# The last two iterations of a software-pipelined attention stage, written out as one ending

### Which function is being tuned?

```python
x = x + tanh(g_xattn[0]) * attention(layernorm(x), ctx, ctx, wq, wk, wv, wo)      # 16 heads
x = x + tanh(g_ffn[0]) * ffn(layernorm(x))          # relu(fc(x) + low rank)^2, then proj
y = layernorm(x)
D = sqrt(max(|ctx|^2 + |y|^2 - 2 * ctx @ y.T, 0))   # 256 x 256 distances of each batch
# dynamic time warping over D, back along the path, then the last feed-forward block
```

### What was edited?

On four engines, iterations 32 and 33 are replaced by one `ending(z, y)` with z = 31 and y = 30 (GpSimd's is written in place); iteration 33 returns at once. SyncE is as before. Three operations of batch 30 write other banks, and `proj` waits for each pair of blocks instead of for three pairs at once.

```diff
+        END_TURN_Y, END_HALF, END_PRODUCTS = s1[0], s1[1], s2[0]
+        def turn_y_bank(b):
+            return END_TURN_Y if at(b, NB - 2) else B_TURN_Y
+        def half_bank(b):
+            return END_HALF if at(b, NB - 2) else B_LOW
+        def products_bank(b):
+            return END_PRODUCTS if at(b, NB - 2) else B_PRODUCTS
...
             def proj(b, t):
                 if t == 0:
-                    w("sq_low", 4 * b.n + 3, 4 * NB)
                     w("x_low", b.n + 5), w("max_split", b.n + 3)
                 for f in range(FT):
-                    if t == 0 and f == FT - 2:
-                        w("sq_low", 4 * (b.n + 1), 4 * NB)
+                    if t == 0 and f % 2 == 0:
+                        w("sq_low", 4 * b.n + f // 2 + 1, 4 * NB)
...
             def low_rank(b):
-                w("x1_res", b.n + 1), w("low_low", b.n), w("half_cp", b.n)
+                w("x1_res", b.n + 1), w("low_low", b.n), w("half_cp", b.n - at(b, NB - 1))
...
             def fc(b, k):
-                    w("dist", b.n), w("vw_cp", b.n + 3)
+                    w("dist", b.n - at(b, NB - 1)), w("vw_cp", b.n + 3)
+                    if at(b, NB - 1):
+                        w("x2_res", b.n)
                 elif k == 1:
-                    w("low_low", b.n + 1), w("half_cp", b.n)
+                    w("low_low", b.n + 1), w("half_cp", b.n - at(b, NB - 1))
...
+            def ending(z, y):                      # TensorE
+                turn_on(z), out_proj(z)
+                proj(y, 0), proj(y, 1)
+                turn_xh2(z), low_rank(z)
+                fc(z, 0), fc(z, 1)
+                turn_y(y)
+                fc(z, 2), fc(z, 3)
+                proj(z, 0), proj(z, 1)
+                turn_half(y), products(y)
+                turn_y(z), turn_half(z), products(z)
+
             def iteration(i):
+                if at(i, NB):
+                    return ending(z, y)
+                if at(i, NB + 1):
+                    return
...
+            def ending(z, y):                      # ScalarE
+                square(y, 3)
+                onT_copy(z)
+                ctx_squares(z), products_high(z)
+                xh2_copy(z), low_copy(z)
+                for k in range(4):
+                    relu(z, k), square(z, k)
+                yT_copy(y), half_copy(y), distance(y)
+                yT_copy(z), half_copy(z), distance(z)
...
+            def ending(i, z, y):                   # VectorE
+                made = norms(i, 0)
+                low_squares(y, 3)
+                on_low(z)
+                residual1(z)
+                variances(2, made, z)
+                w("ln_rstd", made + 1, 2 * NB + 5)
+                ln2(z)
+                low_half(z)
+                residual2(y)
+                low_rank_half(z)
+                variances(1, made + 1, y)
+                w("ln_rstd", made + 2, 2 * NB + 5)
+                ln3(y)
+                for k in range(4):
+                    low_squares(z, k)
+                y_low(y)
+                residual2(z)
+                variances(1, made + 2, z)
+                w("ln_rstd", made + 3, 2 * NB + 5)
+                ln3(z)
+                y_low(z)
...
             def iteration(i):                      # GpSimd
+                if at(i, NB):
+                    x1_rstd(i, z), products_low(z)
+                    rstd(i)
+                    squares(z)
+                    halves(y)
+                    return
```

More of the change, by code:

```diff
@@ L519, in turn_y @@
                 w("x1_res", b.n + 2)
-                transposes(B_TURN_Y, yn).then_inc(e["y_t"], 1)
+                transposes(turn_y_bank(b), yn).then_inc(e["y_t"], 1)
             def turn_xh2(b):
@@ L528, in turn_half @@
                 w("halves", b.n + 1), w("x1_res", b.n + 2), w("y_low", b.n + 1), w("low_low", b.n + 1)
-                pe.transpose(B_LOW[:, 0, 0:P], hpart[:].rearrange("p t r -> p (t r)"), ident[:])\
+                pe.transpose(half_bank(b)[:, 0, 0:P], hpart[:].rearrange("p t r -> p (t r)"), ident[:])\
                     .then_inc(e["half_t"], 1)
@@ L534, in products @@
                 w("vw_cp", b.n + 4)
+                bank = products_bank(b)
                 for t in range(T):
@@ L537, in products @@
                         block = slice(t * P, t * P + P)
-                        pe.matmul(B_PRODUCTS[:, t, :], cD[b.p][0][:, c, block], yT[1][:, c, :], start=(c == 0), stop=False)
-                        pe.matmul(B_PRODUCTS[:, t, :], cD[b.p][1][:, c, block], yT[0][:, c, :], start=False, stop=False)
-                        pe.matmul(B_PRODUCTS[:, t, :], cD[b.p][0][:, c, block], yT[0][:, c, :], start=False, stop=False)
+                        pe.matmul(bank[:, t, :], cD[b.p][0][:, c, block], yT[1][:, c, :], start=(c == 0), stop=False)
+                        pe.matmul(bank[:, t, :], cD[b.p][1][:, c, block], yT[0][:, c, :], start=False, stop=False)
+                        pe.matmul(bank[:, t, :], cD[b.p][0][:, c, block], yT[0][:, c, :], start=False, stop=False)
                     if t == 0:
                         w("half_cp", b.n + 1)
-                    last = pe.matmul(B_PRODUCTS[:, t, :], ones[:], hrows[:], start=False, stop=True)
+                    last = pe.matmul(bank[:, t, :], ones[:], hrows[:], start=False, stop=True)
                 last.then_inc(e["ab_mm"], 1)
@@ L748, in yT_copy @@
                 w("y_t", b.n + 1), w("ab_mm", b.n)
-                act.activation(yT[0][:], B_TURN_Y[:], ACT.Copy).then_inc(e["yT_cp"], 1)
+                act.activation(yT[0][:], turn_y_bank(b)[:], ACT.Copy).then_inc(e["yT_cp"], 1)
             def xh2_copy(b):
@@ L762, in half_copy @@
                     rows = slice(32 * t, 32 * t + 32)
-                    last = act.activation(hrows[rows, t * P:t * P + P], B_LOW[rows, 0, 0:P], ACT.Copy)
+                    last = act.activation(hrows[rows, t * P:t * P + P], half_bank(b)[rows, 0, 0:P], ACT.Copy)
                 last.then_inc(e["half_cp"], 1)
@@ L791, in distance @@
                 for t in range(T):
-                    last = act.activation(dd[:, t, :], B_PRODUCTS[:, t, :], ACT.Relu, bias=aa[b.p][:, t:t + 1], scale=-2.0)
+                    last = act.activation(dd[:, t, :], products_bank(b)[:, t, :], ACT.Relu, bias=aa[b.p][:, t:t + 1], scale=-2.0)
                 last.then_inc(e["dist"], 1)
+            def ending(z, y):
[7 more added lines that the diff above has]
+                yT_copy(z), half_copy(z), distance(z)
             def iteration(i):
                 s, a, ct, z, y = i.off(1), i.off(2), i.off(3), i.off(-1), i.off(-2)
+                if at(i, NB):
+                    return ending(z, y)
+                if at(i, NB + 1):
+                    return
                 if there(a):
@@ L960, in y_low @@
                 w("yT_cp", b.n + 1)
-                v.tensor_tensor(yT[1][:], B_TURN_Y[:], yT[0][:], ALU.subtract).then_inc(e["y_low"], 1)
+                v.tensor_tensor(yT[1][:], turn_y_bank(b)[:], yT[0][:], ALU.subtract).then_inc(e["y_low"], 1)
             def x_stats(b):
@@ L1044, in normalise, with variances @@
                     .then_inc(e["normed"], 1)
+            def variances(slot, made, b):
+                if slot == 1:
+                    w("halves", b.n)
+                aggregate(slot, slot + 1)
+                c = slice(T * slot, T * slot + T)
+                w("ln_rstd", made, 2 * NB + 5)
+                v.tensor_scalar(ln_v[:, c], ln_mv[:, c, 1], EPS, None, ALU.add).then_inc(e["ln_var"], 1)
+            def ending(i, z, y):
[20 more added lines that the diff above has]
+                y_low(z)
             def iteration(i):
                 s, a, nx, z, y = i.off(1), i.off(2), i.off(3), i.off(-1), i.off(-2)
+                if at(i, NB):
+                    return ending(i, z, y)
+                if at(i, NB + 1):
+                    return
                 if there(a):
@@ L1155, in rstd @@
                 c = slice(T * slots[0], T * (slots[-1] + 1))
-                w("ln_var", norms(i, 1), 2 * NB + 5)
+                w("ln_var", norms(i, 2 if at(i, NB) else 1), 2 * NB + 5)
                 w("ln1", i.n + 3), w("ln3", i.n - 2)
@@ L1160, in x1_rstd @@
             def x1_rstd(i, b):
-                w("ln_var", norms(i, 2), 2 * NB + 5), w("ln2", b.n)
+                w("ln_var", norms(i, 1 if at(i, NB) else 2), 2 * NB + 5), w("ln2", b.n)
                 c = slice(2 * T, 3 * T)
```

### Where does the old version spend its time?

The page is one execution under the profiler, slowest core; times in us unless marked ns, Lnnn a source line. Parts: engine busy times, 40 slices in busy tenths (PEclk is TensorE's granted clock), DMA queues, the critical chain, the costliest instruction groups (busy, mean ns, idle before and its releaser), DMA issues. The chain is left out here.

```text
span 1764.6 us, 37315 instructions
## 1 busy us (share of the span) xinstructions
PE 1340.7 (76%) x11430; PEld 1068.1 (61%) x11461; DVE 1496.3 (85%) x4194; ACT 1138.9 (65%) x2399; POOL 639.5 (36%) x1094
## 2 busy tenths in 40 slices
PE   4799999999999999999999962323321005888996
PEld 3578888888888988888898752000000003666664
DVE  6778888888888888888888745999998998999995
ACT  3567777777777777777777642433334004999997
POOL 3333343434334343433433223000000004777885
PEclk8999999999999999999999996555555557999999
DMA  6454544545454454545444212222210003232221
GB/s 178 118 148 120 158 129 135 148 117 154 119 156 129 135 149 118 155 120 152 129 141 129 75 25 84 52 61 60 61 32 3 0 0 102 75 95 90 90 85 43
DMA packets 322941, 179.55 MB, mean 102 GB/s; under 512 B 93793, under 2 KB 318193, under 8 KB 322802
## 3 DMA queue, kind: packets, MB, share of 16 engines
q1 hardware_dynamic: 322802, 178.07, 36.1%
HBM read 122.91 MB, written 50.33 MB: 98 GB/s over the span
## 5 line engine op out<-in xcount | busy, mean ns | idle before, releaser
L1033 DVE TENSOR_REDUCE nmax<-s 128x2 f32<-128x512 f32 x512 | 328.2, 684 | 7.2 <-PE s L467 3.6
L740 ACT ACTIVATE pts<-s 128x512 f32<-128x512 f32 x512 | 278.6, 603 | 47.8 <-PE s L484 47.7
L1147 POOL TENSOR_TENSOR r<-rl 128x512 f32<-128x512 f32 x128 | 133.4, 1042 | 190.5 <-DVE r2l L1002 108.5
L467 PE MATMUL s<-kst,qst 96*128 96x256 bf16 x1024 | 163.6, 275 | 17.8 <-DMA qst<-q_parts_dram 9.8
L484 PE MATMUL s<-qst,kst 128*128 128x256 bf16 x1024 | 157.5, 275 | 5.9 <-ACT pts L740 5.0
L1425 PE MATMUL gate<-diag,one 128*128 128x512 f16 x35 | 21.3, 608 | 171.7 <-DVE left L1516 171.7
L567 PE MATMUL wb<-x2l,wfcT 128*128 128x256 f32 x512 | 143.6, 302 | 0.7 <-ACT dd L792 0.7
L770 ACT ACTIVATE rl<-wb,fscl 128x256 f32<-128x256 f32 x256 | 109.6, 492 | 46.1 <-PE wb L571 46.1
L568 PE MATMUL wb<-x2h,wfcT 128*128 128x256 f32 x512 | 132.7, 281 | 0.0
L433 PE MATMUL wb<-wprT,r2l 128*128 128x256 f32 x512 | 129.6, 292 | 2.8 <-DVE r2l L1002 2.8
L1541 DVE SCALAR_TENSOR_TENSOR hop<-iota,path,steps 32x256 f32<-32x256 f32 x255 | 120.7, 473 | 12.3 <-DMA steps<-step 3.4
(11 more groups left out here) (304 smaller groups left out, 4548.4 us busy)
## 6 DMA issues: line engine op xcount, KB each, us to landing
kst<-k_parts_dram SPq DMA_DIRECT2D x384, 64.0 KB, 2.6
qst<-q_parts_dram SPq DMA_DIRECT2D x384, 64.0 KB, 2.4
k_parts_dram<-kp SPq DMA_DIRECT2D x32, 384.0 KB, 5.3
q_parts_dram<-qp SPq DMA_DIRECT2D x32, 384.0 KB, 3.1
xin<-in_x_dram SPq DMA_DIRECT2D x32, 256.0 KB, 3.1
cT_raw<-in_ctx_T_dram SPq DMA_DIRECT2D x32, 256.0 KB, 5.6
xres<-in_x_dram SPq DMA_DIRECT2D x32, 256.0 KB, 4.6
cin<-in_ctx_dram SPq DMA_DIRECT2D x32, 256.0 KB, 4.8
```

What stands on the lines that cost most here:

```text
L467: last = pe.matmul(s1[h % 2][:, t, :], qst[b.p][0:MAXROW, h, t * P:t * P + P], kst[b.p][0:MAXROW, h, :], start=True, stop=True)
L740: act.activation(pt[h % (2 * HPG)], s2[h % 2][:], ACT.Exp).then_inc(e["expd"], 1)
L1033: v.tensor_reduce(nmax[:, T * h:T * h + T], s1[h % 2][:], AX.X, ALU.max, negate=True)\
L1147: pool.tensor_tensor(r2[:], rl[:, k % 2], rl[:, k % 2], ALU.mult)\
```

### What were the times without the change?

| | us |
|---|---|
| time, median of 3 (lowest, highest) | 1768.37 (1765.04, 1771.04) |
| the profiled execution, its own time | 1766.41 |
| its span | 1764.6 |
| busy in the span: PE, DVE, ACT, POOL | 1340.7, 1496.3, 1138.9, 639.5 |

### What happened to the run time?

Run time stayed within half a per cent, down by 0.30%.

| | before | after |
|---|---|---|
| median of 13 runs, us (lowest, highest) | 1768.92 (1765.04, 1771.70) | 1763.06 (1760.88, 1765.64) |
| ratio after : before, 95% interval | | 0.9970 [0.9962, 0.9977] |
| span of the profiled execution, us | 1764.6 | 1760.6 |

The change makes the kernel 5.9 us faster, 0.33%. Busy times hardly move (PE 1344.8, DVE 1497.1, ACT 1139.1, POOL 638.5 us): the work is the same, and its order has changed. PE alone is up by 4.1 us.

The account below looks back on a forecast made before the run. Where the change acts, no engine is full: the time is one dependent chain on four engines. 6.4 us won up to low_rank_half, less 0.2 lost in the last proj, gives about 6.2: 1762 us, range 1757.5 to 1766.

Parts of the forecast that it names:

- residual1 4.9 us earlier: Last batch's residual1 on VectorE: with out_proj ahead of batch 30's proj, it can start at about 1039.35 instead of 1044.24.
- low_rank_half 6.4 us earlier: Last batch's low_rank_half: starts near 1048.5 instead of 1054.94, with batch 30's residual2 (0.69 + 0.69 + 0.75 us) before it.
- the norm would stay at its length: Last batch, residual1 to the end of ln2: stays at 4.6 us, as the same GpSimd subtraction runs beside it.
- TensorE has room: Up to the last low square: nothing new is slower, turn_y sits between fc 1 and fc 2; squares keep 1.91 us per group.
- The last proj gives back 0.2 us: Behind the last low square: 20 of 32 matmuls left, with a cold clock 3.9 us at 0.21 each, against 3.7 before.
- Batch 30's products fit into the last batch's residual and norm: Near attention's end: the other batch's products, about 3 us, fit into the 4.4 us of the last batch's residual and norm.
- The tail from residual2 to the last distance stays: Last batch's end, residual2 to distance, 1069.01 to 1079.52 before: claimed to stay unchanged.
- The next stage moves with the last store: After attention's end: the next stage starts behind the last store and moves with it.
- The way to a slower kernel: TensorE's gaps keep the clock low throughout: some 86 matmuls cost 0.09 us more each, 7.7 us; 1770 us; chance of slower 0.04.

### Why the kernel became faster, and where the forecast held

The forecast was 1762 us, a gain of 6.2 from a sum of terms, and the kernel took 1763.06 us against 1768.92, a gain of 5.9. The direction and the size held. One step inside the sum missed, one held by luck, and a saving that the sum did not have made up for half of what was missed.

**The main cause.** Attention's end is one dependent chain through the last batch (31), and work of the batch before it (30) stood in that chain twice. In the new order the last batch's out_proj, residual and norm come before batch 30's proj, residual and norm, and batch 30's transposes and distance products no longer stand ahead of the last batch's feed-forward: the transposes go between its fc matmuls, the products behind its proj. The last distance comes 5.82 us earlier, counted like all marks here from the last write of attention's normalised output, and that is the kernel's gain. Only both halves together win. With the products late but the front in the old order the last distance came 0.83 us earlier than before (kernel 1767.51 us, no measurable gain), as residual1 stayed at 9.17 us, where it is at 4.34 with both. With the front early but the products in the old place the last distance came 2.24 us later (kernel 1771.15 us), as the normed rows, early now, waited for batch 30's transposes; 1.2 us of this are out_proj at half clock in that execution, and the order accounts for the rest.

**residual1 4.9 us earlier: held.** Measured 4.83.

**low_rank_half 6.4 us earlier, though batch 30's residual2 now stands before it: held.** Measured 6.63. That the norm would stay at its length held as well: the norm's last step takes 1.68 us, as it took 1.67 before, beside GpSimd's 1.28 us subtraction, while the same operation for batch 30 with GpSimd idle takes 0.73. In the Trainium skill, "SBUF — State Buffer", section "Who interferes with whom", VectorE's tensor_scalar can contend with GpSimd for a shared pair of ports; the two durations agree.

**"TensorE has room", and so nothing new is slower up to the last low square: this step failed.** The clock's cost for fc was put at nothing. fc 0 and fc 1 ran at the lower clock (granted 0.50), at 0.21 us per matmul instead of the 0.12 of before; between the end of batch 30's proj and fc TensorE had idled 0.95, 1.52 and 0.65 us. From low_rank_half to the last low square it took 10.69 us instead of 9.66: the first relu's gain was 5.97 us and no longer 6.63, the low squares came 2.13, 2.06 and 1.91 us apart instead of 1.91 each, and the last one's gain was 5.60 us instead of 6.4. With extra matmuls in the gaps fc ran at 1.00, and the same stretch took 9.65 us (that kernel: 1760.82 us). This is one profiled execution, against five with the same late products and no extra matmuls, in which fc 0 started at half clock.

**The last proj gives back 0.2 us: the number held (0.30), its working did not.** The forecast took the 3.7 us behind the last low square as mostly at the lower clock. The 0.70 that it read was the mean of a window that began 1.9 us earlier: of these 3.7 us only 1.5 were at 0.50, and 2.2 at 1.00. After the change it put all 20 remaining matmuls at 0.21 us, which makes 4.2 us and not its 3.9. In fact six of the 20 ran at the full clock and 13 at half, and it took 4.02 us against 3.72. Had all 20 been at half clock, six or seven more matmuls at 0.09 us each would have made it about 0.9 us worse instead of 0.30 (an estimate from the two paces). With the 20 at full clock, as in three other kernels, the loss would have been a gain: from the start of the last low square to residual2 it took 3.4 us there, against 4.41 before and 4.71 after the change.

**Batch 30's products fit into the last batch's residual and norm: held.** They ended 2.45 us before the last transposes.

**The tail from residual2 to the last distance stays: 0.5 us off.** It is 9.99 us instead of 10.51: the last transposes took 0.66 us where they took 0.97, and the first of the last products ran at the full clock. The idle time ahead of these transposes was 2.45 us instead of 4.43, with batch 30's products before it; in all six kernels with the products late it was 1.0 to 2.6 us and the transposes took 0.66, in the two others it was 4.4 and they took 0.97 and 1.12. The failed step cost 1.0 us, and this 0.5 us made up for half of it: that the total came out closer than its terms is luck.

**The next stage moves with the last store: held.** Its table load starts 3.91 us behind the last distance's start in both kernels.

**What the change did not need.** With batch 30's products in the shared banks again, the waits for that, and batch 30's transposes behind all of fc, the kernel took 1761.09 us: the banks of their own carry nothing of the gain. With the old wait at the head of proj it took 1763.10 us, against 1763.18 for the changed kernel on the same chip: nothing either.

**The way to a slower kernel,** half clock for all 86 matmuls and so 7.7 us lost, came true for 20 matmuls of fc and 13 of the last proj; most of the last products were at half clock too, but all of them had been before. Its price was too high for this reason: before the change 14 matmuls of proj and the 14 last products had run at half clock already.

### What carries over to other kernels?

When a software pipeline drains, its steady order is wrong: nothing is left to hide behind the oldest batch's work, so put the last batch's chain first on every engine and the older one's leaves into its gaps, on all engines at once, as half of the reordering can cost time (2.2 us here). Mark the chain's stations relative to a common event before and after, and allow for TensorE's work behind new gaps running at half clock, as fc did here and the last proj in some kernels. Separate banks and finer waits are worth adding only where such marks show a wait that they end.

### What did the runs show of the hardware?

- The same work can meet either clock at the same place. out_proj, behind the same idle time (1.47 and 1.41 us), took 0.12 us per matmul in the changed kernel and 0.21 in the kernel with extra matmuls, which differs from it only further on, and by a wait ahead of out_proj that moved the transposes before it by 0.09 us; this moved residual1 from 4.34 to 5.56 us behind the last write of `on`. Of six profiled executions with out_proj behind such a gap two ran it at half clock; what decides is open.
- Between two executions of the changed kernel the places moved little: of the last proj's 20 matmuls 13 ran at half clock in one and 14 in the other, and the third relu started 20.03 and 19.90 us behind that write. The Trainium skill, "TensorE: Matmul & The Clock Gate", section "What's actually happening", names the two levels 1.2 and 2.4 GHz and says that the point of the change varies from run to run; the two traces agree.
- Short idle times of TensorE cost in what follows. Behind idle times of 0.95, 1.52 and 0.65 us fc began at a granted clock of 0.50, and 1.0 us of the gain was lost up to the last low square.
- The ending began between 1033.34 and 1038.67 us in eight profiled executions, which share all code ahead of it but for one wait in proj. A change worth 6 us can't be read from two absolute times; the marks counted from one event agreed within 0.2 us in two executions of the same kernel.
